# The GpSimd layer norm written as an addition of negated means and a product

**Profiler page.** One profiled execution on the slowest core, in us unless ns is written; L12 is line 12 of the kernel. 1 busy time (PEld: TensorE's weight loads), 2 busy tenths in 40 slices (PEclk: granted clock), 3 DMA queues, 4 the chain that ended last, 5 costly groups with the idle time before them and its releaser, 6 DMA issues.

```text
span 434.9 us, 15361 instructions
## 1 busy us (share of the span) xinstructions
PE 346.8 (80%) x5630; PEld 256.8 (59%) x5630; DVE 290.3 (67%) x1031; ACT 239.8 (55%) x604; POOL 269.6 (62%) x349
## 2 busy tenths in 40 slices
PE   4778999999889878888776778768758878879880
PEld 2455666676556556565453546547647767768770
DVE  6967988989958897879864676465636545444440
ACT  3566898889848677777673533343313433333330
POOL 6568645588668858876864446366555556556662
PEclk9968999999979999999995856567959999898997
DMA  5353454333231221221111111411133222222110
GB/s 122 94 148 99 127 126 129 81 106 96 76 121 61 89 84 61 88 84 35 46 62 34 40 36 56 110 36 54 59 93 109 83 83 80 79 76 72 51 40 0
DMA packets 47157, 34.01 MB, mean 78 GB/s; under 512 B 9800, under 2 KB 42955, under 8 KB 47083
## 3 DMA queue, kind: packets, MB, share of 16 engines
q1 hardware_dynamic: 42440, 23.90, 19.9%
q0 software_dynamic: 4352, 9.00, 6.3%
q10 hardware_dynamic: 292, 0.13, 0.1%
HBM read 17.13 MB, written 10.04 MB: 62 GB/s over the span
## 4 chain that ended last, share of the span: by engine, by line
PE 46%; DVE 15%; issue 13%; ACT 9%; another core or an unknown queue 7%; POOL 6%; SPq 2%; DMA 1%; DVEq 1%; POOLq 0%; ACTq 0%
PE sc L1254 8%; PE m L1344 7%; PE sc L1132 5%; PE pv L1207 5%; PE pv L1213 3%; PE m L1306 3%; DVE mx L987 3%; PE sc L1125 3%; PE sc L1142 3%; ACT PT L601 2%; ACT PT L599 2%; ACT kT L573 2%; POOL out L474 2%; PE sc L1246 2%
## 5 line engine op out<-in xcount | busy, mean ns | idle before, releaser
L474 POOL DMA_INDIRECT out<-fo,rr x71 | 72.0, 1015 | 51.1 <-DVE fo L1058 30.3
L987 DVE TENSOR_REDUCE mx<-sc 128x8 f32<-128x512 f32 x128 | 82.0, 682 | 31.7 <-PE sc L1142 16.2
L403 POOL DMA_INDIRECT records<-XR,pos x64 | 63.3, 989 | 28.9 <-issue 15.8
L599 ACT ACTIVATE PT<-sc 128x512 f32<-128x512 f32 x64 | 38.1, 595 | 52.5 <-issue 29.1
L1207 PE MATMUL pv<-PT,V 128*32 128x64 f32 x2048 | 53.8, 236 | 16.0 <-issue 10.1
L1058 DVE SCALAR_TENSOR_TENSOR fo<-m,rr 128x128 f32<-128x128 f32 x71 | 24.8, 350 | 61.4 <-PE m L1344 40.4
L1207 PEld LDWEIGHTS pv<-PT,V 128*32 128x32 f32 x2048 | 38.1, 118 | 28.4 <-issue 16.0
L1132 PE MATMUL sc<-Qd,kT 32*128 32x128 f32 x1024 | 51.7, 297 | 3.4 <-issue 3.1
L1254 PE MATMUL sc<-fxT,w1s 128*128 128x128 f32 x284 | 49.5, 301 | 5.9 <-DVE w1s L975 3.3
L1344 PE MATMUL m<-w,fgT 128*128 x284 | 52.8, 312 | 0.0
L587 ACT ACTIVATE fgT<-sc 128x256 f32<-128x256 f32 x71 | 27.2, 382 | 38.8 <-PE sc L1254 26.2
(11 more groups left out here) (208 smaller groups left out, 711.0 us busy)
## 6 DMA issues: line engine op xcount, KB each, us to landing
rr<-records SPq DMA_DIRECT2D x71, 72.0 KB
XC<-in_x SPq DMA_DIRECT2D x16, 256.0 KB
C<-in_ctx SPq DMA_DIRECT2D x16, 256.0 KB
Qd<-Qf SPq DMA_DIRECT2D x64, 64.0 KB
Kd<-kb SPq DMA_DIRECT2D x64, 32.0 KB
w<-in_L_ffn_W SPq DMA_DIRECT2D x16, 128.0 KB, 2.9
out<-fo,rr POOLq DMA_INDIRECT x71, 2.2
w1l<-in_L_ffn_W SPq DMA_DIRECT2D x8, 128.0 KB, 4.1
```

The costliest lines, as they stand in the source:

```text
L403: nc.gpsimd.indirect_dma_start(out=records, out_offset=bass.IndirectOffsetOnAxis(ap=pos[:, u:u + 1], axis=0), in_=XR[:, u, :], in_offset=N ...
L474: nc.gpsimd.indirect_dma_start(out=out_rows, out_offset=bass.IndirectOffsetOnAxis(ap=rr[q][:, R_ID:R_ID + 1].bitcast(U32), axis=0), in_=fo ...
L599: nc.scalar.activation(pt[:, 0:2], sc[:, 0:2, 256:512], ACT.Exp)
L987: nc.vector.tensor_reduce(mx[c % 2][:, t:t + 2, HI * u:HI * u + HI], sc[:, t:t + 2, 0:256].rearrange("p t (i k) -> p t i k", i=HI), AX_X, ...
```

**Timings so far.**

| what | value |
|---|---|
| median of 3 runs | 438.58 us (434.55 to 438.98) |
| profiled execution, its own time | 436.66 us |
| span of the profiled execution | 434.9 us |
| busy: TensorE, VectorE, GpSimd, ScalarE | 346.8, 290.3, 269.6, 239.8 us |
| `xn` on GpSimd, 56 instructions | 44.8 us |

**Reference program.**

```python
def _layernorm(x, eps=1e-05):
    m = jnp.mean(x, axis=-1, keepdims=True)
    v = jnp.var(x, axis=-1, keepdims=True)
    return (x - m) / jnp.sqrt(v + eps)

# gated cross-attention: 16 heads of 8 features
q = layernorm(x) @ W_q + b_q;  k = ctx @ W_k + b_k;  v = ctx @ W_v + b_v
x = x + tanh(g_xattn) * (softmax(q k^T / sqrt(8)) v @ W_o + b_o)
# gated mixture of 8 experts, the best one for each token (hidden width 256)
x = x + tanh(g_ffn) * best_gate * (gelu(layernorm(x) @ W1[e] + b1[e]) @ W2[e] + b2[e])
```

**Change tried.** In `deviation`, from chunk 2 on, a further small instruction of GpSimd multiplies the four means by -1 into a new tile `nmean` and counts up a new semaphore. `norm` waits for that count and computes `(x + nmean) * rstd` in place of `(x - mean) * rstd`. Shapes, types, the engine and the order of all else stay.

```diff
                 else:
                     nc.gpsimd.tensor_scalar(XR[:, CU * c:CU * c + CU, R_MEAN], mv[c % 2][:, :, 0], bmean[:, 1:2], None, ALU.add)
+                    nc.gpsimd.tensor_scalar(nmean[:, :], mv[c % 2][:, :, 0], -1.0, None, ALU.mult).then_inc(nmean_ok, 1)
                 pool.wait_ge(rstd_ok, c + 1)
...
             def norm(c):
                 deviation(c)
+                pool.wait_ge(nmean_ok, c - 1)
                 pool.wait_ge(xT_ps, c)
                 for u in range(CU):
-                    i = nc.gpsimd.tensor_scalar(xn[:, u, :], XC[c % 3][:, u, :], mv[c % 2][:, u, 0:1], rstd[:, u:u + 1],
-                                                ALU.subtract, ALU.mult)
+                    i = nc.gpsimd.tensor_scalar(xn[:, u, :], XC[c % 3][:, u, :], nmean[:, u:u + 1], rstd[:, u:u + 1],
+                                                ALU.add, ALU.mult)
                 i.then_inc(xn_ok, 1)
```

More of the change, by code:

```diff
@@ L120, in gated_block @@
         st, mv = sb("st", [P, CU, 6]), [sb(f"mv{i}", [P, CU, 2]) for i in range(2)]
-        ve, rstd = sb("ve", [P, CU]), sb("rstd", [P, CU])
+        ve, rstd, nmean = sb("ve", [P, CU]), sb("rstd", [P, CU]), sb("nmean", [P, CU])
         std = [sb(f"std{i}", [P, CU]) for i in range(3)]
@@ L183, in gated_block @@
         chain = sem("chain")
-        st_ok, mv_ok, ve_ok, rstd_ok, xn_ok, xb_ok = (
-            sem(n) for n in ("st_ok", "mv_ok", "ve_ok", "rstd_ok", "xn_ok", "xb_ok"))
+        st_ok, mv_ok, ve_ok, rstd_ok, nmean_ok, xn_ok, xb_ok = (
+            sem(n) for n in ("st_ok", "mv_ok", "ve_ok", "rstd_ok", "nmean_ok", "xn_ok", "xb_ok"))
         xT_ps, cT_ps, xT_sb, cT_sb = (sem(n) for n in ("xT_ps", "cT_ps", "xT_sb", "cT_sb"))
```

**Effect.** Run time went up by 1.6%.

The changed kernel took 446.78 us, the median of 10 runs (441.26 to 451.56), against 439.65 us of the kernel before in 10 runs (434.55 to 443.19): a ratio of 1.0159, 95% interval 1.0103 to 1.0215. The change is slower by 1.6%, outside the range of the forecast. The profiled executions lie further apart than the medians (spans 434.9 and 446.7 us), so single traces are read here for where time goes, and the ratios for how much. The kernel before itself took 440 to 448 us on the several chips used, so every ratio is to runs of it on the same chip. Ratios compare the faster runs of each kernel, those within 1.5% of its fastest, and so can differ from the quotient of the medians beside them, which are of all runs.

What follows compares the result with a forecast made beforehand. GpSimd idles waiting for ScalarE, so of about 8 us saved in its norm only 1 to 1.5 us (0.3%), from two crowded chunks on the chain of waits, reaches the end: likeliest 437.2 us, range 432.5 to 440.3.

Steps and rivals of the forecast that it cites:

- The new form's price: GpSimd's norm, attention stage: each xn instruction falls from 809 ns to 610, the middle between floor 416 and ceiling 809.
- The time won: Of about 8 us GpSimd saves in the norm, most lengthens its 46.4 us idle before the mask product, waiting for ScalarE.
- some 5 us of slack: Late chunk: xn ends at 198.88 us, transposes start at 203.97; GpSimd then idles 3.68 us, so little gain reaches the end.
- The chain of waits: It runs through a late chunk's xn for 3.33 us; two such chunks gaining 0.6 us each move the end 1 to 1.5.
- The way to the other side: Addition costs what subtraction does, 14 negations are pure load, shifted sends meet VectorE's routing worse: about 440 us.

**Why the prediction was wrong.**

The forecast was 437.2 us, a gain of 0.3%; the kernel took 446.78 us, 1.6% more than before.

The main cause: the norm became some 1.1 us shorter in each chunk, and all that GpSimd does behind it came that much sooner: the bias addition (two inputs, 512 columns), in two chunks the weight fold (a two-input subtraction of 1024 columns), and the record sends (indirect DMAs of finished rows). Shown both ways: with 1.3 us of useless work put between the norm and the bias addition the changed kernel took 0.985 of the kernel before, with the same work behind the bias addition 0.9987, and with the negations but the old subtraction 0.9923; and the kernel before took 1.0155 times as long when only its bias addition was moved forward. The loss arises in two places of about equal size.

The first is a collision with VectorE. The bias addition now starts just as VectorE does its routing products, which choose the experts, and the weight fold meets the normalization of the attention output; VectorE stood still until GpSimd was done, and its busy time rose from 290.3 to 298.4 us with the same 1031 instructions. From the fifth tile to the 25th, before any record is sent and with TensorE granted 2.4 GHz throughout, the tiles took 64.90 us before and 67.79 us after (67.54 and 68.84 us in two more traces); with the useless work ahead of the bias addition they took 65.05 us. Most of this is the weight fold's: with the bias addition as early and the fold put back they took 65.68 us.

The second is the record sends. The four tile slots around the first of them took 19.2 us before and 22.6 to 23.1 us in three traces of the changed kernel. With the sends of two chunks 1.2 us later they took 19.56 us in place of 23.08 on the same chip, at nearly the same granted clock (0.83 and 0.85), and the kernel took 1.0098 of the kernel before in place of 1.015, though these two intervals overlap. TensorE's matmuls came in lumps in the slow slots with nothing shown that they waited for; what held TensorE up was not found.

The two come to 6 to 8 us, against 7.1 us between the medians. That is an estimate from single traces, and these start unevenly: three of the same changed kernel reached their first tile's reciprocal at 41.23, 44.37 and 44.66 us, with TensorE granted 0.85, 0.68 and 0.74 of its clock from 18 us to there.

- *The new form's price lies between 416 and 809 ns, taken as 610.* The bounds held; the size was off. It took 455 ns, near the floor, and the negation 232 ns and not 190. GpSimd saved 16.5 us where about 8 were forecast (19.7 less 3.2 us).
- *The time won mostly lengthens GpSimd's idle time before the mask product.* Right: 46.4 us became 70.5 us.
- *So little of it reaches the end, and in a late chunk some 5 us of slack lie on either side of the norm.* This step failed. The slack was real (in the same chunk of the changed kernel xn ends at 208.24 us and its transposes start at 213.81 us; on the other side, ahead of the next mask product, the row read for it has 3.68 us and not 5), but it was read as freedom to move. What an engine with slack does next still lands somewhere: the forecast asked who waits for xn, and its sum had no term for what the instructions behind xn would fall on. In the traces that was 2.6 to 3.9 us on VectorE and 3.4 to 3.9 us around the first sends.
- *The chain of waits runs through xn in two crowded chunks, worth 1 to 1.5 us.* In one of them the chain led through a VectorE product of 1.82 us, usually 0.25, that ended 0.12 us after the bias addition. This was read as time to be gained by a shorter norm; it was a warning of what the addition does to VectorE's products where it meets them.
- *The way to the other side: addition costs what subtraction costs, the negations are load, and shifted sends meet the routing worse, 440 us.* The premise fell, since addition is cheaper and the negations alone left the kernel at 0.9923. The shift was named, with the wrong size and as a side effect of extra load.

**What to carry to other kernels.**

A faster instruction on an engine that idles is a shift of everything behind it; before pricing the gain, list what comes next on that engine and which instructions of the other engines lie there in time. Where two engines hold each other up, an instruction's place can be worth more than its duration: 1.3 us of useless work in each chunk made this kernel about 1% faster ahead of one addition than behind it (ratios to before 0.985 and 0.9987). A busy time that rises on an engine whose program did not change is the row to look for first.

**What the runs showed of the hardware.**

On GpSimd a 128x128 instruction with two per-partition operands took 797 to 810 ns as subtraction and product, and 451 to 458 ns as addition and product.

VectorE's instructions with two inputs, and small casts, were held up under GpSimd's two-input additions until those ended: a 96-column product took 1.35 us and not 0.25. A cast of 8 columns took 3.12 us, through the bias addition and a run of back-to-back small instructions behind it. The Trainium skill, SBUF — State Buffer, section "SBUF: two separate sides", says that VectorE and GpSimd share one pair of ports under an exclusive lock, and that of a VectorE instruction with two SBUF inputs and a GpSimd instruction that reads SBUF the later one waits for the whole of the first; the additions here agree: the 96-column product began at 107.70 us, under a bias addition that ran from 107.66 to 108.94 us, and ended at 109.05 us.

The norm's addition form held VectorE up in the same way. It was seldom met early: of 12 normalizations of the attention output that began under the changed kernel's xn, eight fell into the last 0.12 us of an xn instruction and one began within 0.02 us of an xn instruction's start and took the usual 0.29 us. The other three had 0.21 to 0.37 us of an xn instruction left, took 0.36 to 0.51 us and ended 0.14 us after it, like this one (start, duration; xn ends at 208.24 us, the normalization at 208.38 us):

```profile
206.52 1.72 POOL L380 TENSOR_SCALAR xn<-XC,nmean,rstd 128x128 f32<-128x128 f32 x4
207.87 0.51 DVE L1011 TENSOR_TENSOR NV<-TV,rec 128x128 f32<-128x128 f32 x1
```

The subtraction form did not hold VectorE to its end. In the trace with the negations and the old subtraction, ten normalizations began with 0.24 to 0.39 us of an xn instruction left, and all took the usual 0.29 us; six of them ended before it. Where that section has the later instruction wait for the whole of the first, these measurements decide for this form. One-input copies of 512 columns, put in place of the bias addition, held VectorE up too, by up to 0.8 us.
